# Row maxima of two cross attentions over pieces of 512 keys, their bf16 split on GpSimd

**Trace summary.** One profiled execution on the slowest core, in us unless ns is written; L12 is line 12 of the kernel. 1 busy time (PEld: TensorE's weight loads), 2 busy tenths in 40 slices (PEclk: granted clock), 3 DMA queues, 4 the chain that ended last, 5 costly groups with the idle time before them and its releaser, 6 DMA issues. The chain is left out here.

```text
span 6438.1 us, 129880 instructions
## 1 busy us (share of the span) xinstructions
PE 5293.2 (82%) x45975; PEld 2778.5 (43%) x45975; DVE 4688.2 (73%) x8528; ACT 2991.3 (46%) x4485; POOL 1965.9 (31%) x2573
## 2 busy tenths in 40 slices
PE   3688676888888759955889999997856999999669
PEld 2354252222222234423558888885443333333234
DVE  6677858999999664458557777764565999999654
ACT  0242044777777512232524444444323777777522
POOL 0300065777777610013146555550034000000000
PEclk6899887999999879977987888887977999999879
DMA  2220082222222200002443433433045222222100
GB/s 67 54 54 14 18 275 66 61 61 57 62 58 60 62 21 1 0 32 91 155 135 112 117 114 114 117 113 106 27 143 182 67 64 67 64 67 65 55 13 13
DMA packets 740085, 486.52 MB, mean 76 GB/s; under 512 B 512088, under 2 KB 673473, under 8 KB 733953
## 3 DMA queue, kind: packets, MB, share of 16 engines
q1 hardware_dynamic: 739584, 479.45, 26.3%
HBM read 281.75 MB, written 196.37 MB: 74 GB/s over the span
## 5 line engine op out<-in xcount | busy, mean ns | idle before, releaser
L1539 ACT ACTIVATE c0a_raised<-c0a_sb 128x1024 f32<-128x1024 f32 (+1 forms) x832 | 836.3, 1025 | 316.0 <-PE c0a_sb L1350 311.6
L1303 POOL TENSOR_SCALAR c0a_prob<-c0a_raised 128x1024 f32<-128x1024 f32 (+1 forms) x832 | 864.7, 1039 | 362.9 <-ACT c0a_raised L1539 330.1
L1539 ACT ACTIVATE c1a_prob<-c1a_sb 128x1024 f32<-128x1024 f32 (+1 forms) x832 | 828.4, 1029 | 203.9 <-PE c1a_sb L1350 200.1
L1427 DVE TENSOR_REDUCE c1a_pmax<-c1a_sa 128x2 f32<-128x802 f32 (+1 forms) x704 | 698.5, 992 | 66.6 <-PE c1a_sa L1318 63.8
L1427 DVE TENSOR_REDUCE c0a_pmax<-c0a_sa 128x2 f32<-128x802 f32 (+1 forms) x704 | 697.2, 990 | 54.8 <-PE c0a_sa L1318 51.9
L1318 PE MATMUL c0a_sa<-c0a_K,c0a_Q 48*128 48x401 bf16 (+1 forms) x2048 | 470.5, 349 | 182.7 <-DVE c0a_pmax L1427 106.6
L1318 PE MATMUL c1a_sa<-c1a_K,c1a_Q 48*128 48x401 bf16 (+1 forms) x2048 | 466.3, 346 | 102.8 <-DVE c1a_pmax L1427 43.8
L1369 PE MATMUL c0a_pv<-c0a_prob,c0a_V 128*9 128x256 f32 x6656 | 524.1, 386 | 4.7 <-POOL c0a_prob L1303 4.1
L1369 PE MATMUL c1a_pv<-c1a_prob,c1a_V 128*9 128x256 f32 x6656 | 519.6, 383 | 0.9 <-issue 0.5
L1318 PEld LDWEIGHTS c0a_sa<-c0a_K,c0a_Q 48*128 48x128 bf16 x2048 | 128.4, 93 | 668.9 <-DVE c0a_pmax L1427 356.1
L3134 PE MATMUL dd_lb<-dd_src 64*128 64x128 f32 (+1 forms) x3584 | 357.1, 345 | 39.0 <-DVE dd_AB L3325 15.8
(11 more groups left out here) (612 smaller groups left out, 10633.6 us busy)
## 6 DMA issues: line engine op xcount, KB each, us to landing
dd_src<-unit_in SPq DMA_DIRECT2D x32, 1024.0 KB, 7.9
k_ctx<-c0k_parts SPq DMA_DIRECT2D x16, 1200.8 KB, 6.0
c0a_K<-k_ctx SPq DMA_DIRECT2D x128, 150.1 KB
k_ctx<-c1k_parts SPq DMA_DIRECT2D x16, 1200.8 KB, 5.9
c1a_K<-k_ctx SPq DMA_DIRECT2D x128, 150.1 KB
unit_in<-ds_raw SPq DMA_DIRECT2D x32, 512.0 KB, 2.6
unit_v<-ds_vs SPq DMA_DIRECT2D x32, 512.0 KB, 2.6
unit_in<-dp_res SPq DMA_DIRECT2D x32, 512.0 KB, 2.9
```

Source lines behind the costliest of these rows:

```text
L1303: pool.tensor_scalar(prob[0:r, in_ring(v, c), :, :, :], raised[0:r, in_ring(v, c), :, :, :], 1.0, math.exp(-FLOOR), ALU.min, ALU.max).then ...
L1427: dve.tensor_reduce(pmax[:, u, :, 2 * pr + s, k], sa2[:, :, 0:w], AX.X, ALU.max).then_inc(a_reduced, 1)
L1539: act.activation(dst[0:r, in_ring(v, c), :, :, :], sb_[0:r, in_both(v, c), :, :, :], ACT.Exp).then_inc(b_exp, 1)
```

**Timings so far.**

| | us |
|---|---|
| median of 3 runs | 6432.62 (6426.55 to 6439.36) |
| the profiled execution | 6439.79 |
| its span | 6438.1 |
| VectorE busy | 4688.2 (73%) |
| GpSimd busy | 1965.9 (31%) |
| TensorE busy | 5293.2 (82%) |

**Reference program.**

```
q = (query @ Wq + bq) -> 16 heads of 8          # 256 queries
k = (context @ Wk + bk), v = (context @ Wv + bv) # 1601 keys
attn = softmax(clip(q k^T * scale))              # the clip in layer 0 only
x = x + (attn v) @ Wo + bo
```

**Change tried.** The pieces become 512 keys wide: three whole pieces (1536 keys) and 65 left-over keys. The combinations (pr, s, k) are now twelve; nine are "two" groups (1024 elements), three give six "one" groups (512 elements). The left-over keys of all four (pr, s) of one row half go side by side into `sa1` (four matmuls of 65 columns, 260 elements) and one reduction makes four maxima; that is the last two "one" groups. 22 groups become 18, and the turn stands at group 7.

VectorE keeps `negm` and, in c0a, `held`. The four steps of the split go to GpSimd, in both stages. In c0a GpSimd's order becomes clip 0, split step 0 of the next unit, clip 1, step 1, clip 2, step 2, clip 3, step 3, clip 4, and so on; each step waits for the one before it (`m_step`), the first for VectorE.

```diff
-    PIECES = -(-LC // 512)
-    QW = -(-LC // PIECES)
+    QW = 512
+    WHOLE = LC // QW
+    REST = LC - WHOLE * QW
...
-    TWOS = 11
-    ONES = 2 * (len(combos) - TWOS)
-    M_AT = 9
+    TWOS = 9
+    ONES = 2 * (len(combos) - TWOS) + 2
+    M_AT = 7
...
         M_STEPS = 6 if clip else 5
+        D_STEPS = M_STEPS - 4
...
+                def split(n, k):
+
+                    pool.wait_ge(m_step, n * M_STEPS + D_STEPS + k)
+                    if k == 0:
+                        if n >= 1:
+                            pool.wait_ge(a_scored, base(n) + m_at(n - 1) + 1)
+                        ins = pool.tensor_copy(mcols[:, :, 0, :], held[:, :, :])
+                    elif k == 1:
+                        ins = pool.tensor_tensor(mrest[:, :, :], held[:, :, :], mcols[:, :, 0, :], ALU.subtract)
+                    elif k == 2:
+                        ins = pool.tensor_copy(mcols[:, :, 1, :], mrest[:, :, :])
+                    else:
+                        ins = pool.tensor_tensor(mcols[:, :, 2, :], mrest[:, :, :], mcols[:, :, 1, :], ALU.subtract)
+                    ins.then_inc(m_step, 1)
+
+                for k in range(4):
+                    split(0, k)
+                for n in range(UNITS):
+                    for c in range(KT):
+                        if clip:
+                            b_clip(n, n % 4, c)
+                        if c < 4 and n + 1 < UNITS:
+                            split(n + 1, c)
...
+                def a_rest(n, v, e):
+                    at = slice(e * HALF, e * HALF + ROWS)
+                    for x in range(4):
+                        pr, s = divmod(x, 2)
+                        ins = pe.matmul(sa1[:, x * REST:(x + 1) * REST], Q[at, v, pr, s * P:(s + 1) * P],
+                                        K[at, v, pr, WHOLE * QW:LC], start=True, stop=True)
+                    return ins
...
+                        dve.tensor_reduce(pmax[:, u, x % 2, :, WHOLE],
+                                          sa1[:, 0:4 * REST].rearrange("p (x w) -> p x w", x=4), AX.X, ALU.max
                                           ).then_inc(a_reduced, 1)
...
                     else:
-                        dve.wait_ge(m_step, done + step)
-                        if clip and step == 1:
-                            ins = dve.tensor_scalar(held[:, :, :], negm[:, :, :], -CLAMP, CLAMP - FLOOR,
-                                                    ALU.max, ALU.min)
-                        else:
-                            k = step - (2 if clip else 1)
-                            if k == 0:
-                                ins = dve.tensor_copy(mcols[:, :, 0, :], held[:, :, :])
...
+                        dve.wait_ge(m_step, n * M_STEPS + 1)
+                        ins = dve.tensor_scalar(held[:, :, :], negm[:, :, :], -CLAMP, CLAMP - FLOOR, ALU.max, ALU.min)
...
-                for step in range(M_STEPS):
+                for step in range(D_STEPS):
                     m_part(0, 0, step)
...
-                            if step < M_STEPS and i < M_AT:
+                            if step < D_STEPS and i < M_AT:
                                 m_part(n + 1, (v + 1) % LOADS, step)
```

More of the change, by code:

```diff
@@ L1155, in cross_attention @@
     ON_DVE = () if clip else ()
-    combos = [(pr, s, k) for pr in range(2) for s in range(2) for k in range(PIECES)]
-    TWOS = 11
-    ONES = 2 * (len(combos) - TWOS)
-    M_AT = 9
+    combos = [(pr, s, k) for pr in range(2) for s in range(2) for k in range(WHOLE)]
+    TWOS = 9
+    ONES = 2 * (len(combos) - TWOS) + 2
+    M_AT = 7
     order = []
@@ L1169, in cross_attention @@
     first_order = [o for o in order if o[0] != "maxima"]
-    assert NG == 22 and order[M_AT][0] == "maxima"
+    assert NG == 18 and 4 * REST <= QW and order[M_AT][0] == "maxima"
     def base(n):
@@ L1190, in cross_attention @@
             raised = st.sb("raised", [P, RING, 2, 2, L])
-        pmax = st.sb("pmax", [P, 2, 2, 4, PIECES])
+        pmax = st.sb("pmax", [P, 2, 2, 4, WHOLE + 1])
         negm = st.sb("negm", [P, 2, 4])
@@ L1315, in a_score @@
                     pr, s, k = combos[combo]
-                    a, b = k * QW, min(LC, (k + 1) * QW)
                     at = slice(e * HALF, e * HALF + ROWS)
-                    return pe.matmul(tile[:, 0:b - a], Q[at, v, pr, s * P:(s + 1) * P], K[at, v, pr, a:b],
+                    return pe.matmul(tile, Q[at, v, pr, s * P:(s + 1) * P], K[at, v, pr, k * QW:(k + 1) * QW],
                                      start=True, stop=True)
+                def a_rest(n, v, e):
[5 more added lines that the diff above has]
+                    return ins
                 def a_group(n, v, i, kind, x, loads, first=False):
@@ L1331, in a_group @@
                             ins = a_score(sa2[:, e, :], n, v, e, x)
+                    elif x < ONES - 2:
+                        ins = a_score(sa1[:, :], n, v, x % 2, TWOS + x // 2)
                     else:
-                        ins = a_score(sa1, n, v, x % 2, TWOS + x // 2)
+                        ins = a_rest(n, v, x % 2)
                     ins.then_inc(a_scored, 1)
@@ L1425, in a_reduce @@
                         pr, s, k = combos[x]
-                        w = min(LC, (k + 1) * QW) - k * QW
-                        dve.tensor_reduce(pmax[:, u, :, 2 * pr + s, k], sa2[:, :, 0:w], AX.X, ALU.max
+                        dve.tensor_reduce(pmax[:, u, :, 2 * pr + s, k], sa2[:, :, :], AX.X, ALU.max
+                                          ).then_inc(a_reduced, 1)
+                    elif x < ONES - 2:
+                        pr, s, k = combos[TWOS + x // 2]
+                        dve.tensor_reduce(pmax[:, u, x % 2, 2 * pr + s, k:k + 1], sa1[:, :], AX.X, ALU.max
                                           ).then_inc(a_reduced, 1)
                     else:
-                        pr, s, k = combos[TWOS + x // 2]
-                        w = min(LC, (k + 1) * QW) - k * QW
-                        dve.tensor_reduce(pmax[:, u, x % 2, 2 * pr + s, k:k + 1], sa1[:, 0:w], AX.X, ALU.max
+                        dve.tensor_reduce(pmax[:, u, x % 2, :, WHOLE],
+                                          sa1[:, 0:4 * REST].rearrange("p (x w) -> p x w", x=4), AX.X, ALU.max
                                           ).then_inc(a_reduced, 1)
@@ L1444, in m_part @@
                     u = v % 2
-                    done = n * M_STEPS
                     if step == 0:
                         dve.wait_ge(a_reduced, base(n + 1))
+                        if not early(n, 1):
+                            dve.wait_ge(m_step, n * M_STEPS)
                         ins = dve.tensor_reduce(negm[:, :, :].rearrange("p e x -> p (e x)"),
```

**Effect.** New time over old: 0.9899, so faster.

The changed kernel takes 6369.38 us (median of 4 runs, 6357.89 to 6374.23), against 6429.59 for the kernel before on the same chip (4 runs, 6423.27 to 6439.36). The ratio is 0.9899 (95%: 0.9879 to 0.9918): about 60 us, 1.0% faster. The forecast was 28 us faster, 6404, within 6355 to 6465.

The account below looks back on a forecast made before the run. Hand-overs of PSUM banks between VectorE and TensorE were taken to pace both stages. c0a -29 us and c1a +1 us sum to -28 us, giving 6404 from the median 6432.6; own range 6376 to 6429, 8-in-10 range 6355 to 6465.

Parts of the forecast that it names:

- forecast of +1 us: c1a stage: period 16.93 against 16.91 us, VectorE's savings going into idle time; +1 us (-3 to +9).
- r: Time the four 65-column left-over matmuls hold TensorE: 0.25 to 0.44 us, taken as 0.32.
- rival 2: c0a: the wait on GpSimd is absorbed, period reaches 16.93, 104 us gained, 6330; chance 0.13.
- the 0.2 that was set as a sign of being wrong: c1a: the prediction is wrong if the period moves by over 0.2 us a unit.
- The wait on GpSimd: c0a: split 0 waits for held and makes clip 1 and later values late; delay 0.36 + 3s = 1.20 us a unit.
- s: Price of one split operation on GpSimd with its waits: 0.28 us, bounds 0.17 and 0.48.
- Rival 3: c0a: split operations hold GpSimd longer; even at s = 0.44, at 0.65 period 19.24, +40 us, 6474; chance 0.19.
- The reductions: VectorE, changed profile: reductions of 1.22, 0.68 and 0.42 us for 1024, 512 and left-over 260 elements.
- Rival 1: TensorE, both stages: left-over group is serial, 0.50 us; periods 0.18 above forecast, +22 us, 6426; chance 0.18.
- the same walk: Following one c1a unit's group issues from TensorE's issue of group 0: period 16.61 + r, forecast 16.93 us.
- The ends: Stage starts: fills before the first unit change by under 1 us and are taken as nothing.

Follow-up runs that it names:

- later split: Whole change, with split step 0 behind clip 1, step 1 behind clip 2, steps 2 and 3 behind clip 3; 6309.01 us, ratio 0.9798 to before.

**Why the prediction was right in sign and short in size.**

In c0a the mechanism held: a gain from the moved operations, cut down by GpSimd's wait for held. In c1a the saved work did go into idle time, but the forecast of +1 us failed. The size came out short, 28 us against 60, for the most part by one term, r. 6369 lies in the range of 6355 to 6465, but under the 6376 to 6429 that the forecast's own terms allowed. The range reached lower only for rival 2, which fell; that it held the result is in part luck. c1a moved by 0.19 us a unit, just under the 0.2 that was set as a sign of being wrong, and by the term named there, r.

**The wait on GpSimd: right.** One unit of c0a of the changed kernel, from the timelines of all engines. Time 0 of the forecast's axis is g0's issue at 1602.26:

```profile
1602.26 0.39 PE L1337 MATMUL c0a_sa<-c0a_K,c0a_Q 48*128 48x512 bf16 x2 [0.43 <-DVE c0a_pmax L1455]
...
1604.53 0.16 DVE L1485 TENSOR_SCALAR c0a_held<-c0a_negm 128x8 f32<-128x8 f32 x1
...
1604.75 0.19 POOL L1314 CAST c0a_mcols<-c0a_held 128x8 bf16<-128x8 f32 x1 [2.32 <-PE c0a_pv L1398]
1605.02 1.04 POOL L1305 TENSOR_SCALAR c0a_prob<-c0a_raised 128x1024 f32<-128x1024 f32 x1
...
1606.12 0.62 PE L1398 MATMUL c0a_pv<-c0a_prob,c0a_V 128*9 128x256 f32 x8 [0.56 <-POOL c0a_prob L1305]
1606.14 0.20 POOL L1316 TENSOR_TENSOR c0a_mrest<-c0a_held,c0a_mcols 128x8 f32<-128x8 f32 x1
```

negm (1603.84) is at 1.58 where 1.57 was worked out, split 0 at 2.49 (2.53), `b_values(1)` at 3.86 (3.91 by the same terms: 2.53 + 0.28 + 1.04 + 0.06). GpSimd's idle time is 2.32 us (2.4 forecast). The later split experiment takes this wait off clip 1 and c0a falls by 0.96 us a unit, where the forecast had the delay at 1.20: the wait and the greater part of its price are shown, and rival 2, that it would be absorbed at these places, falls.

**s: right.** 1604.75 to 1605.02 is 0.27, and the next two steps of this unit hold GpSimd 0.29 and 0.27 (0.28 taken). Rival 3 needed 0.44 or more and falls. A cast costs no more than a tensor_tensor; the tile view of the first and last steps, in ns:

```profile
L1314 POOL CAST c0a_mcols<-c0a_held x64: 189/189/190, 1011.2 to 2139.3; 128x8 bf16<-128x8 f32 x64
...
L1320 POOL TENSOR_TENSOR c0a_mcols<-c0a_mrest,c0a_mcols x64: 201/202/203, 1012.0 to 2143.4; 128x8 bf16<-128x8 f32 x64
```

**The reductions: right.** 1.22, 0.68 and 0.42 us were forecast (tile view, ns; 128x1024 and 128x512 are one whole group each, 128x260 a left-over group):

```profile
L1455 DVE TENSOR_REDUCE c0a_pmax<-c0a_sa x576: 1215/1226/1228, 993.7 to 2137.2; 128x2 f32<-128x1024 f32 x192
L1459 DVE TENSOR_REDUCE c0a_pmax<-c0a_sa x384: 680/681/694, 994.8 to 2134.8; 128x1 f32<-128x512 f32 x192
L1462 DVE TENSOR_REDUCE c0a_pmax<-c0a_sa x128: 419/421/423, 1008.3 to 2138.4; 128x4 f32<-128x260 f32 x128
```

**r: the term that was mis-sized.** The step "So r is 0.25 to 0.44; I take 0.32" failed: the value was 0.12, below the lower bound. TensorE's timeline in c1a, a chunk with a 512-column group and one with a left-over group:

```profile
5375.51 0.39 PE L1337 MATMUL c1a_sa<-c1a_K,c1a_Q 48*128 48x512 bf16 x2
...
5376.05 0.62 PE L1398 MATMUL c1a_pv<-c1a_prob,c1a_V 128*9 128x256 f32 x8
...
5378.10 0.23 PE L1344 MATMUL c1a_sa<-c1a_K,c1a_Q 48*128 48x65 bf16 x2
...
5378.17 0.22 PE L1344 MATMUL c1a_sa<-c1a_K,c1a_Q 48*128 48x65 bf16 x2
...
5378.54 0.62 PE L1398 MATMUL c1a_pv<-c1a_prob,c1a_V 128*9 128x256 f32 x8
```

From a 512-column group to the values it is 0.54 us, of which 512 columns at 2.4 GHz are 0.21, so 0.33 is the rest; from a left-over group it is 0.44, which leaves 0.11 for the four matmuls. Streaming 260 columns is 0.11 as well. The four weight loads into one row group cost nothing that can be seen, and doubling the four added 0.12. Both bounds came from rows of other work. The lower one took the 0.063 us between two weight loads of `b_scores` as the price of a load, but behind a fill that distance is no such price. The same four loads, where TensorE has waited for the exponential, in TensorE's timeline of weight loads in c1a before:

```profile
5413.22 0.12 PEld L1350 LDWEIGHTS c1a_sb<-c1a_Q,c1a_K 51*128 51x128 bf16 x4 [0.21 <-ACT c1a_prob L1539]
```

One load lasts 0.09 us and all four 0.12, so they start 0.01 us apart (here they alternate row groups, as in the rows that the forecast used). The upper bound is the distance of f32 transposes of 128 columns.

With r = 0.12 the same walk gives 16.61 + 0.12 = 16.73 for c1a (measured 16.77) and 16.73 + 0.36 + 3 x 0.28 = 17.93 for c0a (17.88).

Rival 1 (r = 0.50, periods 0.18 above the forecast) falls with it. The Trainium skill, page "TensorE: Matmul & The Clock Gate", section "Part 3: Packing small matmuls — row/col tiling", says that a weight load overlaps a running matmul only when its row group differs; these rows disagree with that for 65-column bf16 matmuls in one row group, and the measurement decides. The same section also says that a load into the background weight buffer is pulled ahead of running matmuls, and that fits these rows.

**Before was read too short.** The 18.60 and 16.91 are single units. The mean of 60 is 18.69 and 16.96, because some units last longer. Windows over two neighbouring units of c0a before (columns as in the windows above):

```profile
1457.56:1476.16 18.60, 16.34 (x193) 1.00 0.25 60
1476.16:1495.89 19.73, 17.82 (x193) 0.91 0.23 57
```

Six of the 60 middle units of c0a are such, 1.1 us longer each; each of them shows a granted clock of 0.91, the other 54 show 1.00. In c1a none is, but the 16.91 is among the shortest there (16.90 to 17.00, one of 17.18). In the changed kernel the middle units of c0a last 17.86 to 17.89 us (one 17.98). That the long units are gone is part of the gain, 0.092 x 60 = 5.5 us, and no step of the forecast had it.

**The ends were left out.** The first two and the last unit of a stage are together 3.7 us shorter in c0a and 4.1 in c1a. The forecast spoke only of the fills before the first unit (under 1 us). Little of this can be put down to the change. The second unit alone makes 1.9 and 3.1 us of it, and it runs while the clock is still low. Windows over the second unit of c0a, before and after (us, TensorE's busy time and count, granted clock, DMA share, GB/s):

```profile
1027.26:1048.97 21.71, 21.32 (x195) 0.71 0.01 2
```

```profile
1029.80:1049.58 19.78, 18.80 (x191) 0.80 0.01 2
```

Its length changes from one kernel to another where the instructions of the stage are the same. In c0a it is 18.73 us in the kernel that differs from the change in c1a alone. In c1a, where the places of the split make no difference, it is 18.89 in the change and 20.14 with the later places, and with the old pieces 18.82 and 21.23.

So the 40 us between -28 and -68.3 (in the two stages) are: the periods' own error, 60 x 0.253 = 15.2 in c0a and 60 x 0.16 = 9.6 in c1a; the units of before that were read too short, 5.5 and 3.2; the ends, 3.7 and 4.1. That is 41.3, less 0.9 because 62 units were forecast and 60 are counted here. Of the 25 us in the periods, r is 2 x 60 x 0.20 = 24 by the walk. What the walk with r = 0.12 then misses stays without a cause: it is 0.04 us a unit too short in c1a and 0.05 too long in c0a.

One count in the forecast is wrong and changes nothing: the reductions of before take 12,808 elements a unit like those after, since the last piece has 398 keys.

**The two parts do not add.** Early in GpSimd's order (as in the change) the wider pieces cost c0a 0.40 us a unit, 17.48 to 17.88. GpSimd's wait for held grows by the same 0.40 (1.92 to 2.32), because negm and held come behind longer reductions, and the clips behind them. With the late places the wider pieces cost nothing (16.91 and 16.92). In c1a they bring 0.19. The gain in c0a is the move's.

**What to carry to other kernels.**

An operation that waits for another engine belongs, in an engine's in-order queue, behind the work whose result is wanted sooner than the awaited one can come: the same four small operations, put one to two clips later, brought 60 us more than at their first places (6369 against 6309). When a busy engine is relieved, see whether its load sets the period or the hand-over of the buffers does; the load taken off VectorE in c1a gave nothing. Take the mean of a steady stretch and the granted clock of each unit, not one period, as the time to beat.

**What the runs showed of the hardware.**

- Four 65-column bf16 matmuls with four weight loads into one row group hold TensorE 0.12 us, four more 0.12 to 0.13.
- A 128x8 operation on GpSimd takes 0.19 to 0.20 us. One that does not depend on the last starts 0.13 to 0.16 us behind it; one that does 0.26 to 0.28 (1608.43 to 1608.71 in the later split); a 128x1024 clip starts 0.27 to 0.29 behind a small operation. From a clip to a small operation it is 1.10 to 1.12.
- Beside clips on GpSimd a 128x8 cast on VectorE takes up to 0.96 us, 0.16 without.
- In every run the first unit of either stage ran at a granted clock of 0.50, and the second at 0.71 to 0.93; the second lasted 18.4 to 21.9 us, and with the same instructions its length differed by up to 2.4 us.
- The granted clock also fell over single units inside otherwise steady stretches, to a mean of 0.91 (0.9 to 1.4 us longer) or 0.84 (2.6 to 2.8 us longer). In c0a 6 of 60 middle units were so lengthened before, 25 with the wide pieces and the split on VectorE, 3 with the small operations doubled, none in the other variants, and none in c1a. These three kernels have the longest undisturbed periods of c0a (18.60, 18.5 and 18.30 us against 18.00 or less); whether that is the cause was not tried.
